# Sums of w2 and attention casts in the second pair of token blocks, w2raw double-buffered, normalisation beside position 0 a position later

### Which function is being tuned?

```python
xn = _layernorm(x, axis=-1)                     # x: (16, 2048, 2048)
x = x + attn(xn, Wq, Wkv, Wk, Wv, Wo) + ffn(xn, router_weight, router_bias, w1, b1, w2, b2)

# attn: q = xn @ Wq; kv = xn @ Wkv; k = kv @ Wk; v = kv @ Wv; window of 128 keys and
# 16 persistent ones, softmax, out @ Wo            (Wq, Wo: 2048x2048, Wkv: 2048x512)
# ffn, over (4, 8192, 2048): the half of the rows with the highest router scores
h = gelu(selected @ w1 + b1)                    # w1: 2048x8192
processed = h @ w2 + b2                         # w2: 8192x2048
# out = xn, with sigmoid(score) * processed added to the selected rows
```

### What was edited?

- `w2_at`: the 32 sums of w2 move from positions 20, 24, ..., 144 to positions 84, 86, 89, 91, ..., 161.
- `att_at`: the 24 attention casts move from positions 21, 25, ..., 113 to 85, 88, ..., 154.
- `w2raw` has two buffers, with semaphores of their own for its loads and stores. The load of one unit waits for the sums of the unit before the last and for the raw stores of the unit that held the buffer. The store of a unit is placed one position earlier in the SyncE queue.
- The tiles of block 1 are normalised one position later, the first beside position 0 (its statistics after V21 of that position, not ahead of it). Block 0 has ten positions of its own in front instead of nine.

```diff
+W2_FIRST = 84
...
-        for pair, alone in (((0, 1), 9), ((2, 3), 3)):
+        for pair, alone in (((0, 1), 10), ((2, 3), 3)):
...
-        self.ln_at = {t: t - FS for t in range(FS, 2 * FS)}
+        self.ln_at = {t: t - FS + 1 for t in range(FS, 2 * FS)}
...
-        self.w2_at = {20 + 4 * u: u for u in range(32)}
+        self.w2_at = {W2_FIRST + 5 * u // 2: u for u in range(32)}
+        self.att_at = {W2_FIRST + 1 + 3 * n: n for n in range(N_TILES)}
...
-    w2raw = A("w2raw", [128, 2, 4, 2, 256], BF16, o_p)
+    w2raw = [A("w2raw%d" % j, [128, 2, 4, 2, 256], BF16, o) for j, o in enumerate((o_p, o_l))]
...
         def w2_sums(u):
-            x, out = w2raw, w2sum
-            e.wait_ge(l_w2, 16 * (u + 1))
+            x, out = w2raw[u % 2], w2sum
+            e.wait_ge(l_w2[u % 2], 16 * (u // 2 + 1))
             if u > 0:
-                e.wait_ge(st_w2, 80 * u)
-            else:
-                e.wait_ge(a_xn, 2 * FS)
+                e.wait_ge(st_w2sum, 16 * u)
+            else:
+                e.wait_ge(a_xn, NT)
...
-        norm_stats(FS)
-        norm_coef(FS)
         for p in range(NPOS):
...
-            if after is not None:
+            if after is not None and p > 0:
                 norm_stats(after)
                 norm_coef(after)
             for step in (V12, VY, V21, VU, V22, V11):
                 combine(p, step)
+                if p == 0 and step == V21:
+                    norm_stats(after)
+                    norm_coef(after)
...
-        apply_norm(FS)
         for p in range(NPOS):
...
-            if p - 1 in F.w2_at:
-                store_w2(F.w2_at[p - 1])
+            if p in F.w2_at:
+                store_w2(F.w2_at[p])
...
         def load_w2(u):
-            if u == 0:
-                e.wait_ge(a_xn, 2 * FS)
-            else:
-                e.wait_ge(v_w2, 3 * u)
-                e.wait_ge(st_w2, 80 * u)
+            if u < 2:
+                e.wait_ge(a_xn, NT)
+            else:
+                e.wait_ge(v_w2, 3 * (u - 1))
+                e.wait_ge(st_w2raw[u % 2], 64 * (u // 2))
...
-            if p >= 21 and p % 4 == 1 and n_cast < N_TILES:
-                e.dma_start(out=wt_d[n_cast], in_=att_source(n_cast)).then_inc(c_att, 16)
-                n_cast += 1
+            if p in F.att_at:
+                n = F.att_at[p]
+                e.dma_start(out=wt_d[n], in_=att_source(n)).then_inc(c_att, 16)
```

More of the change, by code:

```diff
@@ L394, in build @@
     st_h = [sem("st_h%d" % j) for j in range(2)]
-    l_w2, v_w2, st_w2, c_att = sem("l_w2"), sem("v_w2"), sem("st_w2"), sem("c_att")
+    l_w2 = [sem("l_w2_%d" % j) for j in range(2)]
+    st_w2raw = [sem("st_w2raw%d" % j) for j in range(2)]
+    v_w2, st_w2sum, c_att = sem("v_w2"), sem("st_w2sum"), sem("c_att")
     t_d, v_d, a_d = sem("t_d"), sem("v_d"), sem("a_d")
@@ L1247, in store_w2 @@
         def store_w2(u):
-            Q, n = u // 8, u % 8
+            Q, n, raw = u // 8, u % 8, w2raw[u % 2]
             e.wait_ge(v_w2, 3 * (u + 1))
@@ L1252, in store_w2 @@
                         in_=w2sum[:].rearrange("p m (d h) n -> p m d (h n)", d=2)
-                        ).then_inc(st_w2, 16)
+                        ).then_inc(st_w2sum, 16)
             for k in range(2):
@@ L1256, in store_w2 @@
                     e.dma_start(out=dst[5 + k, D].rearrange("p (h n) -> p h n", h=2),
-                                in_=w2raw[:, k, 2 * D:2 * D + 2, k, :]).then_inc(st_w2, 16)
+                                in_=raw[:, k, 2 * D:2 * D + 2, k, :]
+                                ).then_inc(st_w2raw[u % 2], 16)
         def store_result(p):
@@ L1341, in sync_program @@
                     wait_results_stored(e, NPOS - 1)
-                    e.wait_ge(st_w2, 80 * 32)
+                    e.wait_ge(st_w2sum, 16 * 32)
+                    for j in range(2):
+                        e.wait_ge(st_w2raw[j], 64 * 16)
                     e.dma_start(out=hT[0][:].rearrange("p n i k t -> p n (i k t)"),
@@ L1379, in load_w2 @@
         def load_w2(u):
-            if u == 0:
-                e.wait_ge(a_xn, 2 * FS)
-            else:
-                e.wait_ge(v_w2, 3 * u)
-                e.wait_ge(st_w2, 80 * u)
-            e.dma_start(out=w2raw[:].rearrange("p i l j n -> p i (l j n)"),
+            if u < 2:
+                e.wait_ge(a_xn, NT)
+            else:
+                e.wait_ge(v_w2, 3 * (u - 1))
+                e.wait_ge(st_w2raw[u % 2], 64 * (u // 2))
+            e.dma_start(out=w2raw[u % 2][:].rearrange("p i l j n -> p i (l j n)"),
                         in_=w2_d[256 * u:256 * (u + 1), :].rearrange("(i p) n -> p i n", p=128)
-                        ).then_inc(l_w2, 16)
+                        ).then_inc(l_w2[u % 2], 16)
         load_group(0)
         e.wait_ge(v_set, 2)
-        for t in range(FS + 1):
+        for t in range(FS):
             inverse_std(t)
@@ L1394, in gpsimd_program @@
                 load_group(1)
-        n_cast = 0
         for p in range(NPOS):
-            if p + 1 in F.ln_tile and F.ln_tile[p + 1] > FS:
+            if p + 1 in F.ln_tile:
                 inverse_std(F.ln_tile[p + 1])
```

### What did one profiled run look like?

One profiled execution on the slowest core, in us unless ns is written; L12 is line 12 of the kernel. 1 busy time (PEld: TensorE's weight loads), 2 busy tenths in 40 slices (PEclk: granted clock), 3 DMA queues, 4 the chain that ended last, 5 costly groups with the idle time before them and its releaser, 6 DMA issues.

```text
span 4956.9 us, 79022 instructions; the slowest of 8 cores (4883.9 to 4956.9 us)
## 1 busy us (share of the span) xinstructions
PE 4637.6 (94%) x24386; PEld 2206.5 (45%) x24659; DVE 2904.5 (59%) x5395; ACT 1381.4 (28%) x3334; POOL 551.4 (11%) x685
## 2 busy tenths in 40 slices
PE   5999888888799999999899999989999999999999
PEld 3444333433344444444455555554444444444444
DVE  6655444444565555545566666655776766676766
ACT  3333323322222333333666666650000000000000
POOL 1101000000000000000000000010220220220210
PEclk9999999999899999999899999999999999999999
DMA  8769999999886755522656666677767677667654
GB/s 193 180 159 194 187 183 185 190 187 181 224 185 145 163 149 151 147 85 103 209 188 196 192 196 192 189 228 250 253 222 246 221 255 246 221 217 254 241 208 177
DMA packets 420928, 966.05 MB, mean 195 GB/s; under 512 B 26992, under 2 KB 220080, under 8 KB 410544
## 3 DMA queue, kind: packets, MB, share of 16 engines
q1 hardware_dynamic: 232672, 606.52, 40.0%
q0 software_dynamic: 154784, 253.80, 25.2%
q10 hardware_dynamic: 33072, 100.67, 5.9%
HBM read 784.72 MB, written 278.92 MB: 215 GB/s over the span
## 4 chain that ended last, share of the span: by engine, by line
PE 77%; DMA 15%; issue 2%; DVE 2%; SPq 2%; ACT 1%; another core or an unknown queue 0%; POOL 0%; DVEq 0%; ACTq 0%; POOLq 0%
PE ps L623 31%; PE ps L580 29%; PE ps L661 8%; DMA wraw<-w 7%; PE ps L645 2%; DMA w2raw<-w 2%; PE ps L652 2%; PE ps L705 2%; PE ps L727 1%; DMA w2s<-w2raw 1%; DMA wr_d<-wraw 1%; DMA wraw<-wr_d 1%; DMA ring<-wt 1%; ACT pT_sb L1172 1%; PE ps L684 1%
## 5 line engine op out<-in xcount | busy, mean ns | idle before, releaser
L623 PE MATMUL ps<-ring,hS 128*128 128x512 bf16 x5017 | 1104.7, 379 | 5.5
L580 PE MATMUL ps<-xr,wsum 128*128 128x512 f16 x4032 | 955.2, 394 | 134.5 <-DVE wsum L793 126.4
L623 PEld LDWEIGHTS ps<-ring,hS 128*128 128x128 bf16 x5120 | 501.0, 98 | 604.1
L1035 DVE SCALAR_TENSOR_TENSOR acc<-ps,gcol,acc 128x512 f32<-128x512 f32 x704 | 521.3, 748 | 320.7 <-PE ps L623 317.1
L580 PEld LDWEIGHTS ps<-xr,wsum 128*128 128x128 bf16 x4032 | 401.0, 101 | 654.5 <-issue 225.1
L580 PE MATMUL ps<-xT,wsum 128*128 128x512 f16 x2688 | 639.9, 381 | 13.9 <-DVE ps L848 13.9
L1106 ACT ACTIVATE hst<-ps,b1T 128x512 bf16<-128x512 f32 x512 | 351.3, 687 | 1035.1 <-DVE m2c L859 359.4
L661 PE MATMUL ps<-ring,qT 128*128 128x512 bf16 x1960 | 464.3, 378 | 14.8 <-DMA ring<-wt 7.3
L623 PE MATMUL ps<-ring,hT 128*128 128x512 bf16 x2006 | 453.7, 379 | 2.4 <-issue 0.5
L580 PEld LDWEIGHTS ps<-xT,wsum 128*128 128x128 bf16 x2688 | 262.4, 98 | 329.3 <-issue 21.3
L848 DVE TENSOR_TENSOR ps<-ps,m5c 128x512 f32<-128x512 f32 x168 | 117.5, 699 | 454.9 <-PE ps L580 454.9
(11 more groups left out here) (116 smaller groups left out, 4510.5 us busy)
## 6 DMA issues: line engine op xcount, KB each, us to landing
ring<-w2s SPq DMA_DIRECT2D x448, 512.0 KB, 5.0
ring<-wt SPq DMA_DIRECT2D x208, 512.0 KB, 7.9
h_d<-hst SPq DMA_DIRECT2D x128, 512.0 KB, 6.7
wraw<-wr_d POOLq DMA_DIRECT2D x120, 512.0 KB, 5.0
hT<-h_d ACTq DMA_DIRECT2D x15, 4096.0 KB, 25.8
wr_d<-wraw SPq DMA_DIRECT2D x42, 1024.0 KB, 15.2
w2s<-w2sum SPq DMA_DIRECT2D x32, 1280.0 KB, 11.1
wraw<-w POOLq DMA_DIRECT2D x64, 512.0 KB, 22.0
```

What stands on the lines that cost most here:

```text
L580: i = e.matmul(f1_bank(p, m)[:], w, moving[m][:, :, c, :], start=(c == 0 and m not in (6, 7)), stop=(c == 7), skip_group_check=m in (6, 7))
L623: i = e.matmul(ps_f[k][:], a[:, c, s * 128:(s + 1) * 128], ring2[tile % RS][:, c % 4, :], start=(c == 0 and m not in (6, 7) and not bias), ...
L1035: ins = e.scalar_tensor_tensor(out, ps, g[:, r:r + 1], out, ALU.mult, ALU.add)
```

### How long did it take before?

| what | us |
|---|---|
| two runs | 4938.08 and 5336.26 |
| median of these | 5137.17 |
| profiled execution, its own time | 4958.44 |
| its span, slowest core (0) | 4956.9 |
| spans of the eight cores | 4883.9 to 4956.9 |
| PE busy | 4637.6 (94%) |
| DVE busy | 2904.5 (59%) |
| ACT busy | 1381.4 (28%) |

### What was expected?

DMA was taken to bound the first pair, while PE ran without a gap in the second. Gains 115 + 10 + 4 less 15 make 114 us off 4938 to 4958, about 4835 us, range 4775 to 4925.

### Did it help?

Faster: a run takes 3.0% less time than it did.

The changed kernel is faster: ratio 0.9697 of its time before, 95% interval 0.9653 to 0.9741. The executions that are compared lie at 4793.83 to 4801.6 us, those of the kernel before at 4930.62 to 4967.55 us, so about 150 us are gone. The profiled execution after took 4794.06 us.

A forecast was written before the change was run, and what follows sets the result against it.

The forecast's parts named there:

- The rate of PE: Second pair: PE runs without a gap at 0.2155 us per matmul, 12.1 us for a position of 56.
- What comes back in the first pair: 400 to 1200 us: about 140 us lost to late weights and lower clock; DMA falls to about 0.8, 115 come back.
- the whole turn: 1200 to 1400 us, from one pair to the next: 51 us lost, of which 10 come back.
- The load queue behind the stores: First pair: the load queue stood 126 us behind the stores of w2, holding back weight loads; the change removes this.
- the charge: Second pair: DMA share rises to 0.9, near saturation in bursts, which costs 15 us.
- The strongest case against: Second pair saturates like the first, loses about 175 us, kernel takes about 5000 us; chance of slower 0.05.
- The later normalisation: Start of the kernel, block 1: the later first normalisation is worth about 4 us.

### Why was the prediction right in its time and wrong in some of its steps?

**The main cause.** In the first pair the 16 DMA engines were saturated (share 1.03 at 600 to 800 us), and moving the loads, stores and casts of w2 and of the attention weights into the second pair took the share to 0.68. Putting things back into the first pair of the changed kernel shows it. With both back it took 4921 to 4945 us, the level of before (4938 to 4949 us beside it, ratio 0.9977); with w2 alone back 4831 to 4843 us; with the casts alone back 4794 to 4795 us, the time of the changed kernel. So the gain hangs on getting below saturation, and the two parts don't add: positions 21 to 83 took 796 us in the changed kernel, 801 with the casts, 843 with w2 and 929 with both (medians of eight cores). The casts are nearly free while the engines have slack and cost the larger part once w2 has filled them. The granted clock went from 0.92 to 1.00 in the same window, as PE no longer stopped for weight sums. What remains open is whether the engines or the memory behind them set the limit.

**The rate of PE.** The forecast took 0.2155 us per matmul from an undisturbed stretch (1392 in 300 us). That held in the changed kernel: 926 to 928 in 200 us. The Trainium skill, page "TensorE: Matmul & The Clock Gate", section "Wait — 56ns, not 53.3ns?", puts back-to-back matmuls of this width at 215.7 ns at full clock; the trace agrees.

**What comes back in the first pair: the step that was mis-sized.** The forecast counted about 140 us lost from 400 to 1200 us, 115 of them to come back because DMA would fall to about 0.8 of the time at full rate. It fell to 0.68 and all came back: PE is busy 199 of 200 us, and the matmuls that took 802 us before in this stretch take 657 after, 145 us less. From 1200 us to the end of the first pair another 33 us came back (137 us before, 104 after), where the forecast counted 10 for the whole turn. The total forecast was a gain of 114 us, to about 4835 us; the measured time is about 4797 us, in the range. This is for the slowest cores. Over the eight cores the first pair's positions 21 to 83 went from 941 to 796 us in the median, where the slowest went from 975 to 797.

**The load queue behind the stores: a reason that was wrong.** The forecast counted the 126 us in which the load queue waited for the stores of w2 as part of what held back the weights. With w2 and casts back but those waits gone, the kernel took 4943 us, no less than with them (4921 to 4945), and PE waited as long for weight sums (101 and 99 us). With w2 alone back the waits made no difference either (4834 to 4844 us without, 4831 to 4843 with them). In the saturated first pair these waits cost nothing of their own. They are not free everywhere: with one buffer for w2 in the second pair the same queue waited 243 us, and one late load at the turn held DVE for 19 us and PE for 17, though the kernel took the time of the changed one in two of three executions. The wrong reason didn't spoil the forecast because the change removed both at once. The Trainium skill, page "DMA: Bandwidth & Descriptors", section "Rules for kernel authors", says that spreading transfers over issuing engines doesn't help bandwidth, since all run on the same 16 DMA engines. No run here moved a transfer from one queue to another; the trace shows that from 400 to 1100 us the GpSimd queue took 53.1% and the SyncE queue 51.7% of these engines before.

**The second pair: the charge was about right, its place was not.** The forecast put its DMA share at 0.9 and charged 15 us for bursts near saturation. The share is 0.90 to 0.91, and positions 84 to 167 took 1028 us before and 1048 after on the slowest cores (medians of eight cores 1029 and 1044). The strongest case against, that it would saturate as the first pair did, didn't come: positions 101 to 167 take 810 us in the median before and after. The whole cost is at the turn, where positions 84 to 100 went from 219 to 234 us (medians). There the tokens of block 3 now load beside w2 and are requested later. SyncE issues in program order, and the changed kernel has the stores of the first unit of w2 ahead of that request (start us, us, instruction):

```profile
1160.05 0.32 SPq L1276 DMA_DIRECT2D h_d<-hst  x1
1165.47 0.37 SPq L1257 DMA_DIRECT2D w2s<-w2sum  x1
1165.89 4.79 SPq L1262 DMA_DIRECT2D w2s<-w2raw  x4
1170.84 1.04 SPq L1250 DMA_DIRECT2D xr<-xnT_d  x2
```

The request came 17 us after the last matmul of position 83, where it came 7 us after it before. DVE after, at the turn (start us, us, instruction, idle before):

```profile
1209.79 2.29 DVE L833 TENSOR_TENSOR xT<-xr 128x4096 f16<-128x4096 f16 x1 [18.10 <-DMA xr<-xnT_d]
...
1218.20 1.22 DVE L799 TENSOR_TENSOR wsum<-wraw 128x2048 bf16<-128x2048 bf16 x1
```

and PE:

```profile
1219.56 5.01 PE L586 MATMUL ps<-xr,wsum 128*128 128x512 f16 x16 [23.22 <-DVE wsum L799]
```

The tokens took 38 us to land, against at most 24 before. DVE waited for them in program order, and the weight sums behind that wait held PE for 23 us. Two runs bear on what lengthened this. In the kernel with w2 back at its old positions, five units in positions 84 to 100 instead of seven and their stores behind the token request, the request came 7 us after position 83, the tokens took at most 20 us, DVE did not wait for them, and positions 84 to 100 took 218 us: the cost of the turn was gone. With the casts back at their old positions, four of them in positions 84 to 100 instead of six, and w2 as changed, the request came 17 us late again, the tokens took 32 us, DVE waited 4.8 us, and these positions took 230 us. How much of the cost is the later request and how much the slower load, no run separates.

**The later normalisation.** The forecast said 4 us. In the traces PE no longer waits 11.6 us for the first normalised tile inside position 0 and gives part of it back in waits for weight sums; position 20 ends 5.2 us earlier on the slowest cores. Not all of that belongs to this part: the medians of eight cores are 361.3 us before, 359.7 with only this part left and 354.2 in the changed kernel. The kernel with only this part left was 0.2% faster than before with an interval that touches none (0.995 to 1.0003), so it is small and not resolved by the times.

### What carries over to other kernels?

Work that shares a saturated resource must be priced together: compute the DMA engine time per unit of work, compare it with what the compute engine needs, and count as gain only what lies above that line; below it further transfers were nearly free here, up to a share of 0.9. A price read below the line is too low above it: the casts took 0.016 us per PE instruction without w2 and 0.024 with it. A long wait in a queue that issues transfers is no cause until a run without it is faster; ask first whether the transfers behind it are slow. Move prefetch work of a later stage to the stretch that has the lowest DMA share, and look at the turns between stretches, where a large load meets an engine that waits in program order, and where a store placed ahead of its request delays it.

### What did the runs show of the hardware?

The saturated share doesn't mean a fixed rate in bytes. From 600 to 800 us it was 1.03 at 187 GB/s before, 1.07 at 208 GB/s with w2 alone back, while the changed kernel's turn moved 217 GB/s at a share of 0.85: share tells of saturation here, and GB/s doesn't. A share over 1 alone doesn't say what PE loses: from 800 to 1000 us the kernel with w2 back and the queue free had 1.07 on its slowest core and ran 1016 PE instructions, where the changed kernel runs 1026. The saturated kernel also varies more, between cores (positions 21 to 83 took 910 to 975 us before, 792 to 798 after) and between measurements, which were partly on different chips: before took 4915 to 4928, 4938 to 4949 and 4931 to 4968 us in three sets, while the changed kernel (4794 to 4802 us) and the one with the casts back, measured in another set (4794 to 4795 us), agree.
